# Second graph layer's join with shares for all rows at once, norm and gate by chunks, expert rows gathered by a row list

## The diff under test

All one-hots of the join (`CVA`, 50 matrices) are made by GpSimd while the last edge tiles are still summed. TensorE first joins the 8 small columns of all 25 blocks, VectorE works out all shares from them in one go, and only then the 256 wide columns are joined by chunks. ScalarE scales the rows' own messages. Statistics, norm, transposes and gate follow chunk by chunk. The normalised rows are written to a plain table `xn_d`; the two places of every row are turned by one-hot matrices (`LOT`, `HIT`, `VALS`) and 50 matmuls into the list `IDXT` of the source row of every tile row, and each tile is gathered from `xn_d` by an indirect DMA of GpSimd with it. The table `xs`, its clearing at the start and the scatter are gone. `shared` and `XTF` change places in memory.

```diff
-            for h in range(2):
-                sp.dma_start(xs.rearrange("(t p) d -> p t d", p=P)[:, :, h * P:(h + 1) * P], zeros[:, 0:2 * P].bitcast(F32).unsqueeze(1).broadcast_to([P, TJ, P])).then_inc(xs_clear, 16)
...
+            for c in range(len(CH)):
+                sp.wait_ge(ln3_ready, c + 1)
+                sp.dma_start(xn_d[C0[c] * P:(C0[c] + CH[c]) * P, :].rearrange("(b p) d -> p b d", p=P), XN[:, C0[c]:C0[c] + CH[c], :]).then_inc(xn_out, 16)
+            sp.wait_ge(x_ready, 2 * NG + len(CH))
             for c in range(1, FC):
                 sp.dma_start(W2A[c], ff1["W2"][:, c * P:(c + 1) * P, :].rearrange("e p d -> p e d")).then_inc(experts_in, 16)
 
-            sp.wait_ge(scattered, 16 * 2 * NB)
-            LAG = XBUF + 2
-            for j in range(TJ + LAG):
-                if j < TJ:
-                    if j >= XBUF:
-                        sp.wait_ge(tile_t_ps, j - XBUF + 1)
-                    sp.dma_start(XST[:, j % XBUF, :], xs[j * P:(j + 1) * P, :]).then_inc(xs_in[j % XBUF], 16)
-                if j == 0:
-                    sp.dma_start(b2all, ff1["b2"].rearrange("e d -> (e d)").partition_broadcast(P)).then_inc(b2_in, 16)
-                if j >= LAG:
-                    i = j - LAG
-                    sp.wait_ge(tile_y_ready, i + 1)
-                    sp.dma_start(ys[i * P:(i + 1) * P, :], YST[:, i % 2, :]).then_inc(ys_out[i % 2], 16)
+            sp.wait_ge(xn_out, 16 * len(CH))
+            sp.wait_ge(routed, 2)
+            sp.dma_start(b2all, ff1["b2"].rearrange("e d -> (e d)").partition_broadcast(P)).then_inc(b2_in, 16)
+            for j in range(TJ):
+                sp.wait_ge(tile_y_ready, j + 1)
+                sp.dma_start(ys[j * P:(j + 1) * P, :], YST[:, j % 2, :]).then_inc(ys_out[j % 2], 16)
...
-            pool.wait_ge(lx_ready, 1)
+            used = -(-NB * 2 * P // ROW)
+            last = ET - ET % RING + used
+            pool.wait_ge(st_ps, (last if last <= ET else ET) + LEAD)
             for b in range(NB):
-                if b >= 2:
-                    pool.wait_ge(joined, b - 1)
                 for j in range(2):
-                    ins = pool.tensor_scalar(CV[:, b % 2, j, :], iotaC[:, :], DMV[:, 1 - j, b + j:b + j + 1], None, ALU.is_equal)
+                    ins = pool.tensor_scalar(CVA[:, b, j, :], iotaC[:, :], DMV[:, 1 - j, b + j:b + j + 1], None, ALU.is_equal)
                 ins.then_inc(join_ready, 1)
 
-            pool.wait_ge(ln_ready, 3 * NG)
-            pool.wait_ge(routed, 2)
-            pool.wait_ge(xs_clear, 32)
-            for b in range(NB):
-                n = P if b < NB - 1 else TAIL
-                for s in range(2):
-                    pool.indirect_dma_start(xs[:, :], bass.IndirectOffsetOnAxis(ap=POSI[0:n, b, s:s + 1], axis=0), XN[0:n, b, :], None).then_inc(scattered, 16)
+            pool.wait_ge(xn_out, 16 * len(CH))
+            pool.wait_ge(inv_done, 1)
+            for j in range(TJ):
+                if j >= XBUF:
+                    pool.wait_ge(tile_t_ps, j - XBUF + 1)
+                pool.indirect_dma_start(XST[:, j % XBUF, :], None, xn_d[:, :],
+                                        bass.IndirectOffsetOnAxis(ap=IDXT[:, j:j + 1], axis=0)).then_inc(xs_in[j % XBUF], 16)
...
+            act.wait_ge(self_in, 1)
+            act.activation(E12[:, :, :, :], E12[:, :, :, :], ACT.Exp).then_inc(self_out, 1)
+
+            def own_rows(c):
+                for b in range(C0[c], C0[c] + CH[c]):
+                    for h in range(HEADS):
+                        hs = slice(h * HC, (h + 1) * HC)
+                        ins = act.activation(HN[:, b, hs], HN[:, b, hs], ACT.Copy, scale=E12[:, 1, b, h:h + 1])
+                ins.then_inc(self_done, 1)
+
+            act.wait_ge(share_ready, 1)
+            own_rows(0)
+            own_rows(1)
+            for c in range(len(CH) + 1):
+                if c < len(CH):
+                    bs = slice(C0[c], C0[c] + CH[c])
+                    act.wait_ge(var3_ready, c + 1)
+                    act.activation(rstd[:, bs], mv[:, bs, 1], ACT.Sqrt, bias=eps[:, 0:1]).then_inc(std3_ready, 1)
+                if c + 2 < len(CH):
+                    own_rows(c + 2)
+                if c:
+                    act.wait_ge(tr3_ready, c)
+                    for k in range(2):
+                        act.activation(XT[:, k, C0[c - 1] * P:(C0[c - 1] + CH[c - 1]) * P], ps[:, 4 + k, 0:CH[c - 1] * P], ACT.Copy).then_inc(xt3_ready, 1)
...
+            pe.wait_ge(small_ready, 1)
             for b in range(NB):
-                c, i = divmod(b, 4)
                 pe.wait_ge(join_ready, b + 1)
-                pe.wait_ge(u_ready, (b + 1) // 4 + 1)
-                if i == 0 and c >= 2:
-                    pe.wait_ge(x_ready, 2 * NG + c - 1)
-                o = ps[:, 4 * (c % 2) + i, 0:ROW]
-                pe.matmul(o, CV[:, b % 2, 0, :], U[:, b, :], start=True, stop=False)
-                pe.matmul(o, CV[:, b % 2, 1, :], U[:, b + 1, :], start=False, stop=True).then_inc(joined, 1)
-
-            transpose_group(2)
-            pe.wait_ge(xt_ready, 6 * NG)
+                for j in range(2):
+                    ins = pe.matmul(ps[:, 7, b * 2 * HEADS:(b + 1) * 2 * HEADS], CVA[:, b, j, :], U[:, b + j, D:ROW], start=(j == 0), stop=(j == 1))
+            ins.then_inc(small_ps, 1)
+
+            def join_rows(c):
+                if c >= 2:
+                    pe.wait_ge(acc_taken, c - 1)
+                for i in range(CH[c]):
+                    b = C0[c] + i
+                    pe.wait_ge(u_ready, (b + 1) // 4 + 1)
+                    o = c % 2 * 1024 + i * D
+                    for j in range(2):
+                        ins = pe.matmul(flat[:, o:o + D], CVA[:, b, j, :], U[:, b + j, 0:D], start=(j == 0), stop=(j == 1))
+                ins.then_inc(joined, 1)
+
+            def turn_rows(c):
+                pe.wait_ge(ln3_ready, c + 1)
+                if c:
+                    pe.wait_ge(xt3_ready, 2 * c)
+                for k in range(2):
+                    for b in range(CH[c]):
+                        ins = pe.transpose(ps[:, 4 + k, b * P:(b + 1) * P], XN[:, C0[c] + b, k * P:(k + 1) * P], ident[:, :])
+                ins.then_inc(tr3_ready, 1)
+
+            def gate_rows(c):
+                pe.wait_ge(xt3_ready, 2 * c + 2)
+                for b in range(C0[c], C0[c] + CH[c]):
+                    for k in range(2):
+                        ins = pe.matmul(ps[:, 6, b * NE:(b + 1) * NE], XT[:, k, b * P:(b + 1) * P], gate[:, k, :], start=(k == 0), stop=(k == 1))
+                return ins
+
             pe.wait_ge(gate_in, 48)
-            pe.wait_ge(x_ready, 3 * NG + 2)
-            for b in range(NB):
-                for k in range(2):
-                    ins = pe.matmul(ps[:, 3, b * NE:(b + 1) * NE], XT[:, k, b * P:(b + 1) * P], gate[:, k, :], start=(k == 0), stop=(k == 1))
+            join_rows(0)
+            join_rows(1)
+            for c in range(len(CH)):
+                if c + 2 < len(CH):
+                    join_rows(c + 2)
+                turn_rows(c)
+                if c:
+                    gate_rows(c - 1)
+            ins = gate_rows(len(CH) - 1)
             ins.then_inc(gate_ps, 1)
             pe.transpose(ps[:, 7, 0:NE * FC], b1r32[:, :], ident[0:NE * FC, 0:NE * FC]).then_inc(b1t_ps, 1)
 
             pe.wait_ge(routed, 1)
             pe.matmul(ps[:, 4, 0:NB * NE], TRI[:, :], SELB, start=True, stop=True)
             pe.matmul(ps[:, 4, NB * NE:2 * NB * NE], ones[:, :], SELB, start=True, stop=True).then_inc(gate_ps, 1)
+
+            for m in range(PAIR):
+                n = P if m < PAIR - 2 else TAIL
+                if m % CUT == 0:
+                    pe.wait_ge(inv_ready, m // CUT + 1)
+                ins = pe.matmul(ps[:, 6, 0:2 * TJ], LOT[0:n, m, :], VALS[0:n, m, :, :].rearrange("p w n -> p (w n)"), start=(m == 0), stop=(m == PAIR - 1))
+            ins.then_inc(inv_ps, 1)
...
+            dve.wait_ge(dve_op, ch.value())
+            dve.nop().then_inc(small_ready, 1)
 
             def scale_rows(m):
                 vs = slice(4 * m, min(4 * m + 4, VG))
@@ -1818,42 +1893,70 @@
                 u = U[:, vs, 0:D].rearrange("p v (h c) -> p v h c", c=HC)
                 dve.tensor_tensor(u, u, fac[:, vs, :].unsqueeze(3).broadcast_to([P, n, HEADS, HC]), ALU.mult).then_inc(u_ready, 1)
 
+            def shares():
+                both = ps[:, 7, 0:NB * 2 * HEADS].rearrange("p (b n) -> p b n", n=2 * HEADS)
+                den, lx = both[:, :, 0:HEADS], both[:, :, HEADS:2 * HEADS]
+                dve.wait_ge(small_ps, 1)
+                ch.link(dve.tensor_tensor(LF[:, :, :], lx, ZS[:, :, :], ALU.max))
+                ch.mark(dve.tensor_tensor(E12[:, 0, :, :], lx, LF[:, :, :], ALU.subtract))
+                ch.mark(dve.tensor_tensor(E12[:, 1, :, :], ZS[:, :, :], LF[:, :, :], ALU.subtract))
+                dve.wait_ge(dve_op, ch.value())
+                dve.nop().then_inc(self_in, 1)
+                dve.wait_ge(self_out, 1)
```

(156 more changed lines are left out.)

## The computation

```python
def _layernorm(x, axis=-1, eps=1e-05): ...
x = x + _L0_gnn_ref(_layernorm(x), ...)          # graph layer 1 (100,000 edge contributions via W1, W2)
x = x + _L0_ffn_ref(_layernorm(x)[None], ...)[0]  # feed-forward with routing
x = x + _L1_gnn_ref(_layernorm(x), ...)           # graph layer 2, below
x = x + _L1_ffn_ref(_layernorm(x)[None], ...)[0]  # top-2-of-8 experts, below

def _L1_gnn_ref(x, edge_index, W, att_src, att_dst, bias):
    h = (x @ W).reshape(N, H, C)                 # 3125 rows, 4 heads of 64
    a_src = jnp.sum(h * att_src[None], axis=-1)
    a_dst = jnp.sum(h * att_dst[None], axis=-1)
    src = jnp.concatenate([edge_index[0], loop]) # 50,000 edges sorted by dst, and a self loop for each row
    dst = jnp.concatenate([edge_index[1], loop])
    alpha = jax.nn.leaky_relu(a_src[src] + a_dst[dst], NEG_SLOPE)
    m = jax.ops.segment_max(alpha, dst, num_segments=N)
    alpha = jnp.exp(alpha - m[dst])
    denom = jax.ops.segment_sum(alpha, dst, num_segments=N)
    alpha = alpha / (denom[dst] + 1e-16)
    out = jax.ops.segment_sum(h[src] * alpha[:, :, None], dst, num_segments=N)
    return jax.nn.relu(out.reshape(N, H * C) + bias)

def _L1_ffn_ref(x, gate_w, gate_b, W1, b1, W2, b2):
    probs = jax.nn.softmax(xf @ gate_w + gate_b, axis=-1)
    top2_vals, top2_idx = jax.lax.top_k(probs, 2)
    cw = zeros.at[arange(N)[:, None], top2_idx].add(top2_vals)
    # for each expert, over the 8 experts:
    h = jax.nn.gelu(xf @ w1 + bb1, approximate=False)   # 256 -> 512
    acc = acc + we[:, None] * (h @ w2 + bb2)            # 512 -> 256
```

## Baseline

| what | value |
|---|---|
| time, median of 3 runs | 2003.13 us (2002.45 to 2003.55) |
| the profiled execution | 2004.76 us, span 2002.9 us |
| join of the second graph layer, 1486 to 1563 us | PE busy 38.29, DVE 55.92, POOL 43.90 us; granted TensorE clock 0.68 |
| norm, gate and routing, 1563 to 1640 us | PE 34.12, DVE 39.38, POOL 1.08 us; clock 0.50 |
| scatter into xs, 1640 to 1708 us | PE 0.00, DVE 0.00, POOL 48.26 us; clock 0.50 |
| expert tiles, 1708 to 1922 us | PE 210.99, DVE 46.71 us; clock 0.98 |
| gather back, 1922 to 2003 us | POOL 50.16, DVE 24.09 us; clock 0.53 |
| statistics of the norm (L1346), 25 blocks | 8.27 us on DVE, from 1563.36 us |
| normalising (L1358), 25 blocks | 8.17 us on DVE, from 1574.15 us |
| wide DVE operations of a full chunk | L1819 1.21, L1841 1.22, L1842 1.24, L1843 1.27, L1845 1.27 us each |
| gate matmuls end, routing starts | 1616.6 us |
| last operation of the routing ahead of the scatter (L1898) | 1637.78 us |
| fills of xs at the start (2 DMAs of 3584 KB) | 25.5 us from issue to landing |
| indirect gather of table rows (L728) | 948 ns on POOL, 2.8 us to landing |

### One profiled run, no edit

The page is one execution under the profiler, slowest core; times in us unless marked ns, Lnnn a source line. Parts: engine busy times, 40 slices in busy tenths (PEclk is TensorE's granted clock), DMA queues, the critical chain, the costliest instruction groups (busy, mean ns, idle before and its releaser), DMA issues.

```text
span 2002.9 us, 26477 instructions
## 1 busy us (share of the span) xinstructions
PE 1433.0 (72%) x7534; PEld 954.0 (48%) x7535; DVE 1029.9 (51%) x2043; ACT 542.0 (27%) x1167; POOL 689.1 (34%) x803
## 2 busy tenths in 40 slices
PE   2549999999999799994467667667765420899940
PEld 1424444466665456673244444344433320799930
DVE  5699999744324654344355555555647540122223
ACT  0226666400000223331233333333420100232310
POOL 5100000133344000014777777777426027000046
PEclk8669999999999889997688887878887555899975
DMA  8100000000200010002444444444200112566644
GB/s 251 59 0 0 0 0 0 0 1 1 70 9 1 7 55 12 11 23 69 109 109 109 109 109 109 109 109 109 68 21 1 63 47 100 189 211 216 206 133 125
DMA packets 98561, 146.74 MB, mean 73 GB/s; under 512 B 15537, under 2 KB 66514, under 8 KB 98325
## 3 DMA queue, kind: packets, MB, share of 16 engines
q0 software_dynamic: 26528, 69.57, 12.4%
q1 hardware_dynamic: 56692, 46.45, 7.7%
q10 hardware_dynamic: 15232, 29.36, 4.2%
HBM read 116.56 MB, written 28.76 MB: 73 GB/s over the span
## 4 chain that ended last, share of the span: by engine, by line
PE 56%; POOL 15%; issue 10%; DVE 9%; DMA 5%; ACT 3%; SPq 0%; ACTq 0%; DVEq 0%; POOLq 0%
POOL mem L728 11%; PE ps L1082 10%; PE ps L1024 8%; PE ps L1228 5%; PE ps L1312 5%; PE ps L1326 5%; PE ps L1134 4%; PE ps L1028 3%; PE ps L1148 3%; DMA mem<-table,mem 3%; POOL xs L745 2%; POOL mem L754 2%; PE ps L1167 1%; PE ps L1233 1%; PE ps L1195 1%
## 5 line engine op out<-in xcount | busy, mean ns | idle before, releaser
L728 POOL DMA_INDIRECT mem<-table,mem x391 | 370.7, 948 | 119.1 <-issue 108.7
L1228 PE MATMUL ps<-mem 128*128 x832 | 290.7, 447 | 7.2 <-issue 1.8
L695 POOL TENSOR_SCALAR mem<-mem 128x128 f32<-128x128 f32 x156 | 105.3, 689 | 484.8 <-ACT mem L802 321.1
L1024 PE MATMUL ps<-mem 128*128 128x400 bf16 x816 | 208.3, 337 | 42.5 <-DVE mem L1493 27.0
L1082 PE MATMUL ps<-mem 128*128 128x384 bf16 x1300 | 225.2, 329 | 4.2 <-DMA mem<-L_gnn_b_dram 3.5
L883 ACT ACTIVATE mem<-ps x416 | 162.6, 391 | 182.1 <-PE ps L1228 153.2
L1493 DVE TENSOR_TENSOR mem<-mem 128x1600 bf16<-128x1600 f16 x204 | 200.8, 984 | 0.0
L800 ACT ACTIVATE mem<-ps x204 | 170.8, 837 | 110.2 <-PE ps L1024 76.4
L1228 PEld LDWEIGHTS ps<-mem 128*128 128x128 f32 x832 | 145.8, 218 | 74.0 <-issue 49.4
L1082 PEld LDWEIGHTS ps<-mem 128*128 128x128 bf16 x1300 | 126.7, 99 | 89.8 <-DMA mem<-L_gnn_b_dram 3.7
L1028 PE MATMUL ps<-mem 128*128 128x400 bf16 x408 | 135.8, 333 | 0.0
(11 more groups left out here) (404 smaller groups left out, 2077.3 us busy)
## 6 DMA issues: line engine op xcount, KB each, us to landing
mem<-L_ffn_W_dram ACTq DMA_DIRECT2D x56, 512.0 KB, 4.3
xs<-mem SPq DMA_DIRECT2D x2, 3584.0 KB, 25.5
mem<-xs SPq DMA_DIRECT2D x56, 128.0 KB, 3.2
ys<-mem SPq DMA_DIRECT2D x56, 128.0 KB, 2.5
mem<-table,mem POOLq DMA_INDIRECT x395, 2.8
mem<-x_dram SPq DMA_DIRECT2D x8, 640.0 KB, 7.5
mem<-L_ffn_W_dram SPq DMA_DIRECT2D x4, 1024.0 KB, 6.7
table<-mem SPq DMA_DIRECT2D x6, 528.0 KB, 3.0
```

The lines of the kernel that those rows point to most:

```text
L728: pool.indirect_dma_start(ring[:, t % RING, :], None, table3[:, :], bass.IndirectOffsetOnAxis(ap=IDX[:, t:t + 1], axis=0)).then_inc(row_in ...
L1024: ins = pe.matmul(flat[:, bass.ds(bank, KW)], OHS[:, h, c, :], KEYS[:, h, c, :], start=False, stop=False, skip_group_check=True)
L1228: pe.matmul(flat[:, bass.ds(bank, ROW)], OH[:, q % 2, s, :], ringW[:, bass.ds(slot, ROW)], start=False, stop=False, skip_group_check=True) ...
```

## Measured

| kernel | median | lowest to highest |
|---|---|---|
| before, same chip and day | 2003.39 us | 2002.3 to 2008.41, 8 runs |
| with the change | 1911.19 us | 1908.53 to 1912.8, 8 runs |

What follows compares the result with a forecast made beforehand. The prediction took a serial stretch from 1486 to 1709.5 us, mostly VectorE, then the gate's matmuls, then GpSimd's scatter, as what the change acts on. From 2003 us it took 40 and 51 us: 1912 us, range 1899 to 1927.

Steps and rivals of the forecast that it cites:

- The second half: First scatter to first expert tile: 70.8 us would become 19 to 20 us of row list and one gather, 51 saved.
- The list's comparisons: In making the row list: two sets of comparisons, of 3328 and 1456 elements, 5.9 us.
- its multiplications: In making the row list: the two products of the compared sets, estimated at 4 to 5 us.
- The first half: From the join's start at 1486 us to the gate's end at 1616.6 us: end at 1576 us, 40 us saved.
- The small joins: At the join's start on TensorE: added matmuls resembling the gate's, 21.5 us at the low clock, ending near 1508 us.
- the tail: End of the first half, after VectorE's chunks: 5 us more until the gate ends.
- TensorE's own bound: Behind the small joins: join 45.6, transposes 11.9, gate 21.5, together 79 us; at the low clock the gate ends near 1587.
- VectorE's of 1572: Behind the small joins: VectorE at about 8.8 us per full chunk, 56 us in all; gate ends near 1572.
- The early one-hots: On GpSimd before the join: 44 us of work that fits ahead of it.
- Removing the fills: At the kernel's start: taking the fills away may return 0 to 2 us.
- The way to slower: Over the expert tiles: gathers not overlapping, 56 times about 4 us, 224 us, giving 2136 us; slower had chance 0.03.

## Afterwards

### Why the prediction was right

The change took away 92.2 us (2003.39 to 1911.19), and the forecast was 1912 us. The main cause is that the 50 scatters, beside which TensorE, VectorE and ScalarE did nothing, gave way to gathers of which only the first is waited for: with the scatter and its table put back, and the rest left changed, the kernel took 1965.9 us, so this part is worth 54.7 us. The other part, the new join with norm and gate by chunks, is worth 38.3 us (from 2004.2 us before on that chip).

- **The second half was forecast as 51 us.** The sum put the row list at 15 us and the first gather at 4 to 5, in place of 71 us from the last routing operation to the first tile. Measured: 13.6 us for the list and 4.8 us for the gather, 53.2 us less in the profile. The list's comparisons were put at 5.9 us and took 5.4, its multiplications at 4 to 5 and took 4.4. What decided it is that the 50 scatters were 50 GpSimd instructions of mostly 0.96 us, 1.27 us apart, while TensorE, VectorE and ScalarE stood still; the gathers are 56 such instructions, 0.945 us each, but only the first is waited for.
- **The first half was forecast as 40 us and gave 37.7.** The small joins, taken to cost as much as the gate's matmuls (21.5 us), took 21.5 us and ended at 1508.3 us (forecast: 1508). VectorE then bounds most of the stretch at 8.24 us for a chunk (forecast 8.8), and ends at 1568.4 us (forecast 1567): what the chunks saved went into two waits, of 2.5 and 1.5 us, for the wide joins. One mis-sized term is the tail: 5 us were allowed between VectorE's last norm and the last gate matmul, and it was 10.5 us. TensorE was behind by the transposes of the last two chunks and the gates of the last three, and did them at a granted clock of 0.50: 16 gate instructions take 3.42 us there, and took 1.85 us in the middle of the stretch.
- **TensorE's own bound was mis-sized too.** The forecast took its work behind the small joins at 79 us, as in the kernel before, and so the end at 1587 us. It was 58.0 us: the wide joins took 29.3 us and not 45.6 (the granted clock was 0.76 on average from 1508 to 1568 us, against 0.68 in the join before), the transposes 9.8 and not 11.9, the gate 18.9 and not 21.5. The forecast then took 1576 us, between this bound and VectorE's of 1572; 1578.9 was measured. The 4 us added for a bound that was too high covered most of the tail that was too short, and that is luck.
- **The early one-hots were said to fit ahead of the join.** They do: GpSimd makes them from 1441.7 to 1471 us, in 29.2 us and not the 44 it was given, and nobody waits for them. Made only when the maxima are known, they cost 12.8 us by the medians (1924.0 us) and 11.4 us at the gate's end in the profiles, since nearly every small join then waits for its own.
- **The overlap of norm, transposes and gate with the joins** is worth 15.0 us: with all of them behind the joins, and the rest changed, the kernel took 1926.2 us. If this and the early one-hots add, which was not tried, they make 27.8 us of the 38. The other 10 were not isolated; shares for all rows in one go and ScalarE's scaling of the rows' own messages are what is left, so which of them gives it is open.
- **Removing the fills was given 0 to 2 us and gave 0.** With two fills of 3584 KB put back at the start the kernel took 1910.9 us.
- **The way to slower, gathers that are not hidden under the tiles, did not occur.** From the first transpose to the end the kernel takes 293.0 us against 293.4. A gather lands 3.8 us (median) after its issue, and three buffers give it some 11 us at 3.7 us a tile.

### What to carry to other kernels

Where many rows are sent one block at a time through a queue before anything can read them, turn the direction round: work out the list of sources once, and let every consumer gather its own tile, so that only the first gather is waited for. This holds while a gather lands sooner than its buffers come round (here 3.8 of some 11 us). When VectorE bounds a pipelined stretch, the tail on TensorE still has to be priced: what is left over of the last chunks, at the clock that rows show for such work (0.50 here). Work that depends on nothing late, as one-hots, belongs under the stage before, and is worth there what its users would otherwise wait (about 12 us here).

### What the runs showed of the hardware

Small joins keep TensorE busy for 21.25 of 21.50 us, and the granted clock stays at 0.50 of full speed (1.2 GHz) all through. The wide joins follow without a pause, and in them it rises to the higher level (2.4 GHz), as the windows of the changed kernel show:

```profile
1508.00:1514.00 6.00, 6.00 (x20) 4.98 (x20) 2.58 (x8) 2.80 (x12) 0.00 (x0) 0.64 0.00 1
1514.00:1521.00 7.00, 6.82 (x32) 5.63 (x30) 6.48 (x11) 6.61 (x24) 0.00 (x0) 1.00 0.01 2
...
1548.00:1552.00 4.00, 4.00 (x29) 3.76 (x28) 3.90 (x4) 1.53 (x5) 0.00 (x0) 1.00 0.09 31
...
1568.00:1579.00 11.00, 11.00 (x53) 10.94 (x53) 0.86 (x4) 2.81 (x5) 0.00 (x0) 0.50 0.98 308
```

One small join's instruction takes 0.215 us at the low level, and gate matmuls of the same shape took 1.85 us for 16, or 0.116 us, at the higher level (from 1548.11 us): the 100 of them would be 11.6 us there, an estimate from these two rows. The Trainium skill, "TensorE: Matmul & The Clock Gate", section "What's actually happening", says that the low clock is the default and that activity releases it; this trace shows an engine that counts as busy throughout and is not released.

GpSimd's comparisons of 128 columns take 29.23 us for 50 in the changed kernel, while VectorE's wide operations mostly have one input in PSUM, and 34.46 us for the same 50 where they were made late and start along with seven wide VectorE operations whose inputs both lie in SBUF (7.87 us). Beside these, TensorE's waits for a pair are 3.5 and 2.2 us instead of 0.23, and the seven VectorE operations take 7.87 us instead of the 7.50 us that they take with GpSimd idle. The Trainium skill, "GPSIMD Engine Reference", section "Key points", says that GpSimd shares its SBUF interfaces with VectorE and contends with VectorE instructions that have two SBUF inputs; the two rows agree with it.
